# Three rows per body of gathers in place of four, in a graph kernel's max-pooling loop

**Profiler page.** The page is one execution under the profiler, slowest core; times in us unless marked ns, Lnnn a source line. Parts: engine busy times, 40 slices in busy tenths (PEclk is TensorE's granted clock), DMA queues, the critical chain, the costliest instruction groups (busy, mean ns, idle before and its releaser), DMA issues.

```text
span 2034.7 us, 32161 instructions
## 1 busy us (share of the span) xinstructions
PE 1314.2 (65%) x8485; PEld 862.2 (42%) x8485; DVE 1458.0 (72%) x3624; ACT 680.8 (33%) x1335; POOL 847.8 (42%) x909
## 2 busy tenths in 40 slices
PE   4899962056666666301587676538998795676677
PEld 3566641045555555201464444425554791111121
DVE  5899992389999999623668888584224626899998
ACT  4666600000000000000366777412000205676676
POOL 0000005166665666672055666400000206787765
PEclk9899985555555555555599889858998797889989
DMA  4999911131111111132032222300000203122211
GB/s 126 302 328 322 318 14 47 32 64 43 43 43 40 44 43 43 45 49 77 27 92 45 56 49 57 93 21 1 1 1 1 91 2 20 34 45 53 44 45 42
DMA packets 127400, 144.54 MB, mean 71 GB/s; under 512 B 25106, under 2 KB 110387, under 8 KB 126905
## 3 DMA queue, kind: packets, MB, share of 16 engines
q1 hardware_dynamic: 101472, 93.08, 15.1%
q0 software_dynamic: 25824, 50.18, 11.4%
HBM read 125.52 MB, written 17.66 MB: 70 GB/s over the span
## 4 chain that ended last, share of the span: by engine, by line
PE 28%; DVE 23%; issue 22%; DVEq 9%; DMA 9%; POOL 9%; ACT 1%; SPq 1%; POOLq 0%; ACTq 0%
PE ps L971 8%; PE ps L566 8%; DVEq L1421 3%; PE ps L1122 3%; DVE arena L1756 3%; PE ps L986 3%; DMA arena<-unit_rows,arena 3%; DVE arena L1802 2%; DVE arena L1762 2%; POOL arena L647 2%; DVE ps L1413 2%; DVE arena L1424 2%; POOL sorted_lists L604 1%; POOL small L711 1%; POOL arena L702 1%
## 5 line engine op out<-in xcount | busy, mean ns | idle before, releaser
L1026 PE MATMUL ps<-ident_bf,arena 128*128 128x128 bf16 x2272 | 268.0, 312 | 202.5 <-DVE small L1413 168.4
L626 POOL DMA_INDIRECT arena<-v_table,index_now x320 | 304.1, 950 | 158.5 <-DVE arena L1424 92.0
L1026 PEld LDWEIGHTS ps<-ident_bf,arena 128*128 128x128 bf16 x2272 | 230.9, 146 | 239.9 <-DVE small L1413 205.3
L1147 PE MATMUL ps<-arena 128*65 128x512 f32 x384 | 209.0, 672 | 49.6 <-DVE arena L1762 49.5
L702 POOL DMA_INDIRECT arena<-head_rows,arena x144 | 180.3, 1252 | 130.5 <-DVE arena L1751 80.0
L971 PE MATMUL ps<-arena,adj 128*128 128x385 bf16 x1024 | 211.3, 329 | 9.8 <-DVEq L1204 9.8
L647 POOL DMA_INDIRECT arena<-unit_rows,arena x144 | 139.7, 970 | 124.8 <-DVE arena L1565 47.6
L1245 DVE MAX8 arena<-ps 128x8 f32<-128x512 f32 x256 | 176.5, 690 | 9.2 <-PE ps L986 6.1
L1413 DVE CUSTOM_DVE_ANT_0 ps<-arena,ps,small 128x2048 f32<-128x2048 f32 x71 | 167.2, 2355 | 16.4 <-issue 14.3
L566 PE MATMUL ps<-arena,adj 128*128 128x384 bf16 x1024 | 169.6, 328 | 6.7 <-DVEq L1665 6.7
L1413 DVE CUSTOM_DVE_ANT_0 ps<-arena,ps 128x2048 f32<-128x2048 f32 x71 | 163.0, 2296 | 15.2 <-issue 13.6
(11 more groups left out here) (267 smaller groups left out, 2253.0 us busy)
## 6 DMA issues: line engine op xcount, KB each, us to landing
arena<-adj_t SPq DMA_DIRECT2D x128, 512.0 KB, 5.4
arena<-v_table,index_now POOLq DMA_INDIRECT x320, 2.5
x_rows<-arena SPq DMA_DIRECT2D x2, 2048.0 KB, 11.4
arena<-unit_rows,arena POOLq DMA_INDIRECT x144
arena<-head_rows,arena POOLq DMA_INDIRECT x144
head_rows<-arena SPq DMA_DIRECT2D x1, 2112.0 KB, 6.7
unit_rows<-arena SPq DMA_DIRECT2D x1, 2096.0 KB, 7.0
v_table<-arena POOLq DMA_DIRECT2D x32, 64.0 KB, 4.5
```

The lines of the kernel that those rows point to most:

```text
L626: pool.indirect_dma_start(gathered[:, s % SLOTS, :], None, table, bass.IndirectOffsetOnAxis(index_now[:, s:s + 1].bitcast(U32), 0)).then_i ...
L1026: ins = nc.tensor.matmul(ps[:, 4 * half + t // 4, (t % 4) * P:(t % 4 + 1) * P], column[:, tt:tt + 1].to_broadcast([P, P]), ident_bf[:], st ...
L1147: ins = nc.tensor.matmul(ps[0:FH + 1, 4 + b * 2 + h, :], cp[:, t, h, :], work3[w][:, h, :], start=(t == 0), stop=(t == T - 1))
```

**Timings so far.**

| | us |
|---|---|
| time, median of 3 runs | 2041.87 (2040.35 to 2043.24) |
| the profiled execution's own time | 2036.47 |
| its span | 2034.7 |
| first gather maximum (VectorE, L1424) starts | 413.07 |
| first gather maximum behind the six rows between | 666.40 |
| last gather with a half behind it; bare pairs from then on | 844.49 |
| last gather maximum starts | 917.40 |
| the last ten of them | 902.77 to 917.40, 1.63 apart |
| first of the last 12 scatters (GpSimd, L631) | 918.53 |
| VectorE busy over the whole span | 1458.0 (72%) |
| GpSimd busy over the whole span | 847.8 (42%) |

**Reference program.**

```python
h = input @ weight
out = jnp.maximum(adj @ h + bias, 0.0)            # (4096, 128)
# _graph_pool(out, adj), 64 nodes at a time:
masked = jnp.where(adj_blk[:, :, None] != 0, out[None, :, :], neg)
pooled = jnp.max(masked, axis=1)
```

**Change tried.** A body of 16 gathers now carries three rows (six halves) instead of four (eight halves). Behind each pair of gathers stood half a row; now the third and the sixth pair of a body have none. The results of consecutive rows go to three columns of `row_top` in turn, not two, and ScalarE works out which by a multiply and a shift. The count of rows placed so far, for the rows between and those after the loop, follows; the last loop goes in groups of three.

```diff
@@ -23,6 +23,8 @@
 SLOTS = 8
 BODY = 16
 BETWEEN = 6
+LONG = 3
+HALVES = (0, 1, None, 2, 3, None, 4, 5)
 FAR = T - HEAD
 BLOCKS = HEAD * P // NB
 TURNS = 72
@@ -253,7 +255,7 @@
         rowmax = misc[:, 3:4]
         rinv = misc[:, 4:8]
         zero_col = misc[:, 8:9]
-        row_top = misc[:, 31:33]
+        row_top = misc[:, 31:35]
         trange = misc[:, 9:17]
         tstep = misc[:, 17:19]
         tmin = misc[:, 19:21]
@@ -321,6 +323,10 @@
         QB = N // NQ
         QT = T // TQ
         block = ctx.enter_context(nc.Block())
+
+        def third(n):
+
+            return (n * 43691) >> 17
 
         def wait_reg(eng, s, value):
 
@@ -777,7 +783,7 @@
 
                     n = act.value_load(rows_list[:, bass.ds(r, 1)], min_val=0, max_val=N - 1)
                     act.wait_ge(sem("mask_used"), r * 2 + 4)
-                    nc.scalar.activation(col(dt_, n), col(row_top, r & 1), ACT.Copy).then_inc(sem("row_max"), 1)
+                    nc.scalar.activation(col(dt_, n), col(row_top, (r - third(r) * LONG) & LONG), ACT.Copy).then_inc(sem("row_max"), 1)
 
                 def open_row(r):
 
@@ -1423,28 +1429,30 @@
                     dve.wait_ge(sem("used"), r * BODY + SLOTS + s)
                     nc.vector.tensor_tensor(tile(pooled, i), tile(pooled, i), gathered[:, s % SLOTS, :], ALU.max
                                             ).then_inc(sem("used"), 1)
-                    if s % 2 == 1:
-                        n = r * (BODY // 4) + s // 4 + rows_ahead
+                    if s % 2 == 1 and HALVES[s // 2] is not None:
+                        row, half = HALVES[s // 2] // 2, HALVES[s // 2] % 2
+                        n = r * LONG + row + rows_ahead
                         with dve.If(n < dense):
-                            dense_half(n, s // 2 % 2, s // 4 % 2)
+                            dense_half(n, half, row)
 
             far = dve.value_load(control[0:1, 1, 3:4], min_val=1, max_val=(T - HEAD) * KEEP // BODY)
             with dve.Fori(0, far) as r:
                 maxima(r, 0)
             for k in range(BETWEEN):
-                n = far * (BODY // 4) + k
+                n = far * LONG + k
                 with dve.If(n < dense):
-                    dense_half(n, 0, k % 2)
-                    dense_half(n, 1, k % 2)
+                    dense_half(n, 0, k % LONG)
+                    dense_half(n, 1, k % LONG)
             with dve.Fori(far, rounds) as r:
                 maxima(r, BETWEEN)
-            with dve.If(dense > rounds * (BODY // 4) + BETWEEN):
-                with dve.Fori(rounds * (BODY // 8) + BETWEEN // 2, (dense + 1) >> 1) as pair:
-                    dense_half(pair * 2, 0, 0)
-                    dense_half(pair * 2, 1, 0)
-                    with dve.If(pair * 2 + 1 < dense):
-                        dense_half(pair * 2 + 1, 0, 1)
-                        dense_half(pair * 2 + 1, 1, 1)
+            with dve.If(dense > rounds * LONG + BETWEEN):
+                with dve.Fori(rounds + BETWEEN // LONG, third(dense + LONG - 1)) as group:
+                    dense_half(group * LONG, 0, 0)
+                    dense_half(group * LONG, 1, 0)
+                    for k in range(1, LONG):
+                        with dve.If(group * LONG + k < dense):
+                            dense_half(group * LONG + k, 0, k)
+                            dense_half(group * LONG + k, 1, k)
             dve.wait_ge(sem("row_max"), dense + 2)
             c.up(nc.vector.tensor_scalar(turn_tile, turn_tile, float(FAR), None, ALU.min))
             nc.vector.memset(zero_col, 0.0).then_inc(sem("pooled"), 1)
```

**Estimate beforehand.** VectorE was taken to set the pace beside gathers, at about 21.2 us a body, just above GpSimd's 20.32. Savings of 30 and 18 us, less 10 us at the tail, net 38 us: 2004 us, range 1991 to 2021.

**Effect.** Faster: a run takes 2.1% less time than it did.

The changed kernel takes 2000.56 us, median of 6 runs (1996.9 to 2002.09), against 2043.4 us, median of 6 runs of the kernel before on the same chips (2040.35 to 2045.89). The ratio is 0.979, 95% interval 0.978 to 0.98: 43 us faster. The profiled execution took 2000.77 us with a span of 1999.1 us, 35.6 us less than the span before.

What follows compares the result with a forecast made beforehand.

Steps and rivals of the forecast that it cites:

- The nine bodies in front of the six rows between: Far gather bodies: each falls from 24.6 to about 21.2 us, saving 9 x 3.4 = 30 us.
- two pairs without a half: In each body of 16 gathers: two bare gather-maximum pairs on VectorE, estimated at 1.2 to 1.5 us without the skipped branch.
- The eleven bodies behind the six rows: Bodies after the rows between: 11 x 21.2 = 233 us where 251 us went before, saving 18 us.
- The rows left behind: After the last gather: five rows run in VectorE's old 27.3 us wait, delaying loads; wait about 38 us, 10 us given back.
- the net forecast of 38 us: Whole kernel: 38 us net saving, with nothing else on the path moving.
- The way to slower: Gathers' DMA paced at 1.63 us everywhere: 20 bodies take 520 us instead of 472, time 2100 us; slower overall given 0.04.

**Why the prediction was right, and where its terms were off.**

The main cause of the gain is the spread of the dense rows over the gather bodies, which fills VectorE's idle end. (A row is the dense pooling of one node, in two halves of 2.3 us on VectorE; a body is 16 gathers, whose maxima VectorE takes in eight pairs.) A body with four rows took VectorE 24.6 us, while GpSimd needs 20.32 us for its 16 gathers; the 71 rows were used up with nearly four bodies to go, and these ran at GpSimd's pace with VectorE almost idle: busy 18.7 us in the last 102 us before the layer's sum. With three rows a body takes 21.07 us, close to what both engines need. VectorE's work stayed (413.5 and 416.0 us from the first gather to the sum); its idle time fell from 119.5 to 78 us. From the first gather maximum to the sum the loop went from 533.2 to 493.9 us, 39.4 us less. The time went from 2043.4 to 2000.56 us; the forecast was 2004 us, with a range of 1991 to 2021.

- The nine bodies in front of the six rows between were to save 30 us, nine times 3.4, by a body of 21.2 us. They saved 31.8. The body was built up as six halves with their pairs, 18.4 us, and two pairs without a half at 1.2 to 1.5 us; the trace has 1.3 us for such a pair and 21.07 us for the body. Right.
- The eleven bodies behind the six rows were to save 18 us and saved 22.8 up to the last gather maximum. The sum took 11 x 21.2 = 233 us; the trace has 228.2. Most of the difference is a matter of where the line is drawn: the last body's own half comes behind the last maximum, and from there to the first of the five rows left it is 3.2 us. The rest, some 1.6 us, is the body, which was 0.13 us shorter than forecast.
- The rows left behind were to give back 10 us and gave back 15.3, with the mechanism as forecast. Five rows, 27 us, run beside the last scatters where VectorE waited before, but the load of the pooled rows is issued only behind them, at 896.10 us, though the last scatter starts at 879.77. Of these 5 us more, 3.2 are the last body's half, which the forecast had counted with the bodies. What is left, some 2 us, is the term that was mis-sized, and lies mainly in the load: the forecast took some 10 us for it, which with TensorE's first four transposes behind it is 12.7 us, the load alone 11.21 after 9.95 before. With six more rows between the two groups of bodies, and so none behind, the stretch from last maximum to sum was 28.9 us again, but the kernel took 2015.27 us (ratio to the kernel before 0.9881, where the change has 0.979): rows between cost their full 5.39 us each, rows at the end 3.
- So the net forecast of 38 us came out as 31.8 + 22.8 - 15.3 = 39.4 us (rounded), and luck has a small part in it: 3.2 us stand in the wrong term and drop out of the sum, and of the rest the forecast had the two groups of bodies 1.8 and 1.6 us too long and the end 2.1 us too short, which partly cancels. The 3.5 us between that and the 43 us timed were not traced; single profiled executions differ by as much outside the loop.
- The way to slower, that the gathers' DMA has a pace of 1.63 us everywhere, did not come. With two rows per body 16 gathers took 20.32 us, 1.27 us each, with VectorE waiting for them. The 1.63 us hold only for the last dozen gathers.
- The three result columns take no part. With four columns alone and four rows per body as before the kernel took 2037.83 us beside 2038.73 (ratio 0.9992, 0.9982 to 1.0001).
- That VectorE and not GpSimd holds the changed body is shown from both sides. In the changed kernel VectorE never waits for a gather but the first. With both bare pairs at the end of the body it does not either, but idles 0.5 us more in each body, with nothing in the profile that it waits for; the body goes to 21.48 us and the kernel to 2006.39 us (ratio to the kernel before 0.9841), though GpSimd's work is the same. With two rows per body VectorE has some 17.5 us of work by the same figures, the body stops at 20.32 us, and VectorE waits for gathers 118 times; the time is 2087.72 us, since 25 rows are then left behind the gathers at 5.39 us each. GpSimd thus is only 0.75 us behind as the next limit of a body.

The Trainium skill, page "Perfetto Trace Analysis", section "DMA Instruction — SWDGE (GPSIMD)", says that the end of such an instruction in the profile is the writing of the descriptors and not the arrival of the data. The trace agrees: the last gather's row ends 0.94 us after its start at 910.39 us in the kernel before, while the chain of waits has its DMA land 6.90 us after that start:

```profile
910.39 0.94 POOL L626 DMA_INDIRECT arena<-v_table,index_now  x1 [0.30 <-issue]
```

```profile
910.39 6.90 DMA arena<-v_table,index_now
```

So GpSimd's rows give the rate at which gathers are issued, and the arrival has to be read from VectorE's waits.

**What to carry to other kernels.**

Where filler work is placed beside a loop that another engine could run faster, place no more of it in a body than makes the body as long as the other engine's, and count whether it lasts to the loop's last body: filler that runs out early has slowed the early bodies for nothing. What is left over then goes behind the loop, where it costs only what it delays, here 15 us for 27 us of work; follow what is released only after it (a load queued behind it) to get that number. That holds as far as the wait there reaches: with 25 rows left in place of five, the twenty more cost 105 us, nearly their full time. Between two short instructions on the engine that holds the loop put no control flow: here a half of 2.3 us in front of the loop's jump hid it, and without it the jump cost 0.5 us a body.

**What the runs showed of the hardware that was not expected.**

A pair of 0.29 us maxima on VectorE with nothing long in front of it starts late by what the sequencer does for it: 0.67 us of idle behind another pair, 0.95 us with a skipped branch in between, 1.18 us with the loop's jump in between. In front of each pair VectorE loads the number of its tile; the second maximum of a pair, which needs no such load, starts some 0.33 us after the first, with almost no idle time. Behind a half of 2.3 us all of this is hidden. The Trainium skill, page "Advanced Engine Details and Errata", section "Control Flow Timing", has about 108 ns for a compare-and-branch; the 0.28 us that the skipped branch adds here, which is the register arithmetic for the row's number, a compare and the branch, is more than that one step, and the 0.5 us at the loop's jump also; how they divide was not measured.

The last dozen gathers land slower than they are issued, 1.63 us apart for 1.27, in the kernel before. From issue to landing a gather takes 2.5 us (median) until then, and 4.1 to 6.6 us in the last nine; in the changed kernel it is 2.5 to 2.6 us, then 5.1 to 7.1 us in the last seven, and the four other kernels show the same rise at the same place, whatever rows stand beside it. So it goes with these gathers, or with their place at the end, and not with VectorE's work. What in them is slower was not tried.
